# Row sums added by whole key tiles, the tiles dealt anew between VectorE and GpSimd

## The edit

One add now takes both 448-column halves of a key tile, so an accumulating add has 896 columns and waits for the second half's exponential. POOL's tiles go from 0, 1, 2, 4, 6, 8, 10 (12 adds a batch) to 3, 5, 7, 9, 10 (4 adds); DVE's from 3, 5, 7, 9, 11 (8 adds) to 0, 1, 2, 4, 6, 8, 11 (6 adds). DVE issues an add at the odd steps. POOL's rotary work, which stood behind its first two adds in batches 1 to 5, now stands ahead of them. The expert's high parts move from steps 7, 9, 12 to 10, 12, 14 and the low ones from 9, 21, 23 to 20, 22, 24 in batches 1 to 6, with similar shifts in batches 0 and 7.

```diff
-POOL_TILES = [0, 1, 2, 4, 6, 8, 10]
+POOL_TILES = [3, 5, 7, 9, 10]
 DVE_TILES = [t for t in range(KT_N) if t not in POOL_TILES]
-POOL_ADDS, DVE_ADDS = 2 * (len(POOL_TILES) - 1), 2 * (len(DVE_TILES) - 1)
+POOL_ADDS, DVE_ADDS = len(POOL_TILES) - 1, len(DVE_TILES) - 1
...
 def high_at(c):
-    return (10, 12, 14) if c == 0 else (7, 9, 12) if c < 7 else (6, 8, 10)
+    return (10, 12, 14) if c < 7 else (8, 10, 12)
 def low_at(c):
-    return (13, 21, 23) if c == 0 else (9, 21, 23) if c < 7 else (9, 12, 14)
+    return (20, 22, 24) if c < 7 else (10, 12, 14)
-def adds_after(tiles, t, j):
-    i = max(tiles.index(t), 1)
-    return 2 * (i - 1) + j + 1
+def adds_after(tiles, t):
+    return max(tiles.index(t), 1)
...
+        def pair(t):
+            return Pr[:, 2 * t % RING:2 * t % RING + 2, :]
...
-            def add(n, c, i, j):                      # POOL
+            def add(n, c, i):
...
-                pool.wait_ge(exp_done, STEPS * b + 2 * t + j + 1)
+                pool.wait_ge(exp_done, STEPS * b + 2 * t + 2)
...
-                nc.gpsimd.tensor_tensor(to, a, Pr[:, (2 * t + j) % RING, :], ALU.add).then_inc(pool_added, 1)
+                nc.gpsimd.tensor_tensor(acc_pool[c % 2], a, pair(t), ALU.add).then_inc(pool_added, 1)
...
-                for j in range(2):                    # POOL's body
-                    add(n, c, 1, j)
                 if has_rope(n, c) and not first(n, c):
                     rope(n, c + 2)
-                for i in range(2, len(POOL_TILES)):
+                for i in range(1, len(POOL_TILES)):
                     if i == len(POOL_TILES) - 1 and has_rope(n, c):
                         low(n, c + 2)
-                    for j in range(2):
-                        add(n, c, i, j)
+                    add(n, c, i)
...
-                nc.vector.tensor_tensor(to, a, Pr[:, (2 * t + j) % RING, :], ALU.add).then_inc(dve_added, 1)
+                nc.vector.tensor_tensor(acc_dve[c % 2], a, pair(t), ALU.add).then_inc(dve_added, 1)
...
-                    if k >= 2 and (k - 2) // 2 in DVE_TILES:      # DVE's body
-                        add(n, c, (k - 2) // 2, k % 2)
+                    if k >= 3 and k % 2 == 1 and (k - 3) // 2 in DVE_TILES:
+                        add(n, c, (k - 3) // 2)
```

More of the change, by code:

```diff
@@ L368, in low @@
                     .then_inc(k_lo_ready, 1)
-            def add(n, c, i, j):
+            def add(n, c, i):
                 b = 2 * n + c
                 t = POOL_TILES[i]
-                pool.wait_ge(exp_done, STEPS * b + 2 * t + j + 1)
-                to = acc_pool[c % 2][:, j, :]
+                pool.wait_ge(exp_done, STEPS * b + 2 * t + 2)
                 if i == 1:
-                    a = Pr[:, (2 * POOL_TILES[0] + j) % RING, :]
+                    a = pair(POOL_TILES[0])
                 else:
-                    a = to
-                    pool.wait_ge(pool_added, POOL_ADDS * b + 2 * (i - 1) + j - 1)
-                nc.gpsimd.tensor_tensor(to, a, Pr[:, (2 * t + j) % RING, :], ALU.add).then_inc(pool_added, 1)
+                    a = acc_pool[c % 2]
+                    pool.wait_ge(pool_added, POOL_ADDS * b + i - 1)
+                nc.gpsimd.tensor_tensor(acc_pool[c % 2], a, pair(t), ALU.add).then_inc(pool_added, 1)
             pool.wait_ge(in_cs, 32)
@@ L527, in body @@
                         act.wait_ge(pv_done, KT_N * bb + kk // 2 + 1)
-                        t, j = kk // 2, kk % 2
+                        t = kk // 2
                         if t in POOL_TILES:
-                            act.wait_ge(pool_added, POOL_ADDS * bb + adds_after(POOL_TILES, t, j))
+                            act.wait_ge(pool_added, POOL_ADDS * bb + adds_after(POOL_TILES, t))
                         else:
-                            act.wait_ge(dve_added, DVE_ADDS * bb + adds_after(DVE_TILES, t, j))
+                            act.wait_ge(dve_added, DVE_ADDS * bb + adds_after(DVE_TILES, t))
                     nc.scalar.activation(Pr[:, k % RING, :], ST[k % 3][0:KP, 0:HALF], ACT.Exp, scale=1.0 / QS)\
@@ L652, in maxima, with add @@
                 nc.vector.tensor_scalar(mx16[:], mx[:], 1.0 / QS, None, ALU.mult).then_inc(mx16_ready, 1)
-            def add(n, c, t, j):
+            def add(n, c, t):
                 b = 2 * n + c
@@ L659, in add @@
                     return
-                dve.wait_ge(exp_done, STEPS * b + 2 * t + j + 1)
-                to = acc_dve[c % 2][:, j, :]
+                dve.wait_ge(exp_done, STEPS * b + 2 * t + 2)
                 if i == 1:
-                    a = Pr[:, (2 * DVE_TILES[0] + j) % RING, :]
+                    a = pair(DVE_TILES[0])
                 else:
-                    a = to
-                    dve.wait_ge(dve_added, DVE_ADDS * b + 2 * (i - 1) + j - 1)
-                nc.vector.tensor_tensor(to, a, Pr[:, (2 * t + j) % RING, :], ALU.add).then_inc(dve_added, 1)
+                    a = acc_dve[c % 2]
+                    dve.wait_ge(dve_added, DVE_ADDS * b + i - 1)
+                nc.vector.tensor_tensor(acc_dve[c % 2], a, pair(t), ALU.add).then_inc(dve_added, 1)
             def merge(n, c):
```

## The program it belongs to

```python
kv_rope = kv_c * cos[None] + _rotate_half(kv_c) * sin[None]
q_r = jnp.einsum('bshq,hqr->bhsr', q_big, W_qr)
k_r = jnp.einsum('bld,hdr->bhlr', kv_rope, W_kr)
scores = jnp.einsum('bhsr,bhlr->bhsl', q_r, k_r)
attn = jax.nn.softmax(scores, axis=-1)          # 8 x 16 x 56 rows of 1500
ctx_c = jnp.einsum('bhsl,bld->bhsd', attn, kv_rope)
...
x = x + attention
x = x + experts(layernorm(x))                   # shared expert + 7 routed, top 3
```

## The kernel as it stood

| what | before |
|---|---|
| median of 3 runs (lowest to highest) | 390.68 us (388.41 to 393.31) |
| the profiled execution: its own time, its span | 392.02 us, 390.2 us |
| busy PE / DVE / ACT / POOL | 339.4 / 276.3 / 197.8 / 193.6 us |
| mean granted TensorE clock | 0.969 |
| POOL row-sum adds L381, 96 of 448 columns | 123.9 us |
| DVE row-sum adds L667, 64 of 448 columns | 60.2 us |
| DVE reductions for the maxima L643, 168 | 105.5 us |

### One profiled run, no edit

How to read it: one execution, slowest core, us unless ns; L and a number is a source line. 1 busy time by engine, 2 the same in 40 slices (tenths; PEclk the granted TensorE clock), 3 DMA queues, 4 the chain that set the end, 5 groups by cost and what they waited for, 6 DMA issues and landing times.

```text
span 390.2 us, 6480 instructions
## 1 busy us (share of the span) xinstructions
PE 339.4 (87%) x2034; PEld 193.9 (50%) x2034; DVE 276.3 (71%) x475; ACT 197.8 (51%) x406; POOL 193.6 (50%) x154
## 2 busy tenths in 40 slices
PE   7781769598989889999999969998999999699996
PEld 6650334133434333445443434443335559499995
DVE  0534597259959949977987996997994586265754
ACT  2442836245746626565476464563775554244431
POOL 9100292576559867728947986864546420000000
PEclk9997899699999969999999999999999999899999
DMA  8995346830135331640731732335252703300000
GB/s 211 297 246 166 127 141 166 188 110 0 55 87 17 47 102 6 21 122 20 26 91 49 23 84 57 12 12 142 10 24 74 23 2 13 14 0 2 25 2 24
DMA packets 16350, 27.70 MB, mean 71 GB/s; under 512 B 5114, under 2 KB 11770, under 8 KB 16196
## 3 DMA queue, kind: packets, MB, share of 16 engines
q1 hardware_dynamic: 16324, 27.37, 37.9%
HBM read 17.99 MB, written 0.46 MB: 47 GB/s over the span
## 4 chain that ended last, share of the span: by engine, by line
PE 48%; DVE 20%; DMA 15%; issue 6%; SPq 5%; ACT 3%; POOL 1%; DVEq 0%; ACTq 0%; POOLq 0%
PE bank L951 13%; DVE mx_part L643 8%; PE bank L1058 6%; PE bank L1087 6%; PE bank L926 5%; DMA G<-in_w_exp 5%; PE bank L1088 5%; DVE G L667 5%; DMA cs<-in_sin 4%; PE bank L970 4%; PE bank L1072 4%; DMA Q_hi<-W 3%; DMA recip<-recip_row 2%; SPq L241 2%; DVE Q_lo L717 2%
## 5 line engine op out<-in xcount | busy, mean ns | idle before, releaser
L381 POOL TENSOR_TENSOR G<-G 125x448 f32<-125x448 f32 x96 | 123.9, 1316 | 53.1 <-ACT G L533 53.0
L533 ACT ACTIVATE G<-bank 125x448 f32<-125x448 f32 x192 | 99.6, 544 | 86.7 <-PE bank L1088 82.9
L643 DVE TENSOR_REDUCE mx_part<-bank 128x1 f32<-128x500 f32 x168 | 105.5, 669 | 35.0 <-PE bank L926 34.7
L951 PE MATMUL bank<-G,V 125*64 125x448 f32 x384 | 85.2, 566 | 0.0
L926 PE MATMUL bank<-K_both,Q_hi 128*128 128x500 f16 x168 | 63.0, 386 | 23.6 <-DVE mx_part L643 18.5
L1087 PE MATMUL bank<-Q_hi,K_both 128*125 128x448 f16 (+1 forms) x192 | 71.3, 371 | 2.4 <-ACT G L533 1.2
L1088 PE MATMUL bank<-Q_lo,K_hi 128*125 128x448 f16 (+1 forms) x192 | 68.4, 356 | 0.0
L667 DVE TENSOR_TENSOR G<-G 125x448 f32<-125x448 f32 x64 | 60.2, 962 | 4.7 <-ACT G L533 4.7
L1087 PEld LDWEIGHTS bank<-Q_hi,K_both 128*125 128x125 f16 x192 | 26.3, 137 | 38.8 <-issue 23.5
L926 PEld LDWEIGHTS bank<-K_both,Q_hi 128*128 128x128 f16 (+1 forms) x168 | 16.3, 98 | 58.2 <-DVE mx_part L643 37.9
L356 POOL TENSOR_TENSOR roped<-kv,cs 125x768 f32<-125x768 f32 x7 | 12.6, 1806 | 64.9 <-DMA V<-roped 64.9
(11 more groups left out here) (110 smaller groups left out, 346.3 us busy)
## 6 DMA issues: line engine op xcount, KB each, us to landing
G<-in_w_exp SPq DMA_DIRECT2D x8, 768.0 KB, 8.5
kv<-in_ctx SPq DMA_DIRECT2D x8, 375.0 KB
V<-roped SPq DMA_DIRECT2D x8, 375.0 KB
W<-in_wq SPq DMA_DIRECT2D x4, 512.0 KB, 11.9
W<-in_wo SPq DMA_DIRECT2D x1, 2048.0 KB, 21.1
recip<-recip_row SPq DMA_DIRECT2D x16, 112.0 KB, 7.9
W<-in_kcq SPq DMA_DIRECT2D x2, 768.0 KB, 9.5
K_hi<-K_both SPq DMA_DIRECT2D x8, 187.5 KB, 8.7
```

Source lines behind the costliest of these rows:

```text
L381: nc.gpsimd.tensor_tensor(to, a, Pr[:, (2 * t + j) % RING, :], ALU.add).then_inc(pool_added, 1)
L533: nc.scalar.activation(Pr[:, k % RING, :], ST[k % 3][0:KP, 0:HALF], ACT.Exp, scale=1.0 / QS)\
L643: nc.vector.tensor_reduce(mx_part[:, r, q:q + 1], MX[(c + i) % 2][:, 0:MXC], X_AXIS, ALU.max).then_inc(mx_read, 1)
L951: last = nc.tensor.matmul(PV[64 * j:64 * j + 64, 0:HALF], V[c % 2][:, t, :], Pr[:, (2 * t + j) % RING, :], start=(t == 0), stop=(t == KT_N ...
```

## Forecast, written ahead of the run

Three engines were taken as close to bounding the attention stage, TensorE first (28.1 of 30 us busy). About 1.2 us won per batch out of 1.9, 8 to 9 us over seven batches, gave 382 us, range 373 to 393.

## On the chip

Slower: a run takes 4.2% more time than it did.

The changed kernel takes 408.17 us, the median of 4 runs (405.89 to 409.4), beside 390.87 us of before: ratio 1.0419, 95% interval 1.0373 to 1.0465, 17.3 us slower. The profiled execution of after took 408.17 us with a span of 406.3 us.

The account below looks back on a forecast made before the run.

Parts of the forecast that it names:

- POOL would be relieved by about 7 us a batch: Attention stage: POOL's 12 adds of 448 columns become 4 of 896, 16.7 us falling to some 10 us a batch.
- A whole-tile add on DVE would take 1.55 us: DVE's row-sum adds: 6 of 896 columns at 1.55 us, 9.3 us a batch, for 7.6 us before.
- the 1.2 us of the forecast: DVE's work per batch: adds cost 1.7 us more, with perhaps 0.5 us back on the split.
- The split would get cheaper: DVE's three split parts of 1.291 us: perhaps 0.5 us back a batch, if POOL slows those as well.
- The later split steps would take away ACT's wait for the weight DMA: ACT in the attention stage: later expert splits remove a wait of 1.6 us a batch that blocks exponentials.
- DVE would need 27 of 30 us and stay just under TensorE: Attention stage: DVE's busy time rises from 26.1 to about 27 us of 30, below TensorE's 28.1.
- About 1.2 us won per batch: Sum for the attention stage: about 1.2 us won per batch, 8 to 9 us over seven batches.
- the 1.9 us that TensorE seemed to leave free: Attention stage: TensorE is busy 28.1 of 30 us, leaving at most about 1.9 us of every 30 to win.
- A whole add between two reductions may delay the maxima: TensorE's wait for the maxima, 4.4 us in 2.9 batches, stays or grows with a whole-tile add between reductions.
- The strongest way to the other side: DVE's adds stay at 1.9 us and delay the maxima; about 32 us a batch, 398 us; slower: chance 0.09.

## Review

### Why the prediction was wrong

The main cause, shown by runs: VectorE (DVE) set the pace of the attention stage, and the change made it stand longer behind GpSimd's (POOL's) wide adds. A VectorE instruction that met one of GpSimd's did not get through before that one had ended: each of the 19 long adds of VectorE in the changed kernel ended 0.95 us after a GpSimd instruction. With POOL's adds cut to 8 of 448 columns the changed kernel took 386.5 us and the kernel before, cut alike, 382.1 us. So POOL's adds cost 21.7 us after and 9.4 us before, and about 12 of the 17 us lost go with them. In the changed kernel no engine's wait for what they deliver shows.

The length of POOL's adds and the new dealing did this together. With POOL's adds only split into halves again the changed kernel took 396.6 us, 11.5 us less. With whole-tile adds on both engines but the old dealing, the kernel took 392.7 us, as before within the noise. DVE's own work in the adds grew as well, from 64 x 0.607 = 39 us to 48 x 1.077 = 52 us, and its standing from some 37 to 50 us.

DVE's busy time and the time rise together over the eight kernels, but for the order of the last two. Standing is worked out as busy less count times the shortest, over adds, merge, ctxT, scalings of the maxima and splits:

| kernel | DVE busy us | of it standing, about | time us |
|---|---|---|---|
| before, POOL's adds nearly empty | 245.1 | 8 | 382.13 |
| changed, POOL's adds nearly empty | 259.6 | 10 | 386.52 |
| before | 276.3 | 37 | 390.87 |
| before with whole-tile adds only | 277.1 | 39 | 392.69 |
| changed, POOL's adds in halves | 281.6 | 33 | 396.64 |
| changed | 298.4 | 50 | 408.17 |
| changed, old split steps | 303.5 | 56 | 415.34 |
| changed, maxima ahead of tile 8's add | 306.3 | 57 | 412.38 |

- *POOL would be relieved by about 7 us a batch.* The size was near: its adds went from 123.9 to 74.2 us, 6.2 us a batch. But it brought no time. POOL's idle time grew instead (its waits for the exponentials from 53.0 to 72.3 us, for the V transfer from 64.9 to 103.6 us).
- *A whole-tile add on DVE would take 1.55 us.* This is the first step that failed. The shape alone takes 1.08 us, and the adds took 1.67 us in the mean and 1.85 us in the very stretch that the price was read from, so 10.0 to 11.1 us a batch for the 9.3 assumed. The estimate took it that a POOL that is busy less slows DVE less. But a DVE instruction that met one of POOL's ended only behind it, and POOL's adds had become 2.07 us long at their shortest, for 1.12 us before.
- *The other DVE instructions were left out of the sum.* At the end of a batch POOL's key split and its last add now fell on DVE's maxima scaling and on the context product (ctxT). These two groups took 10.4 and 15.6 us for 4.2 and 7.7 before, 14.1 us more. In all DVE's busy time grew by 2.8 us a batch, for the 1.2 us of the forecast.
- *The split would get cheaper:* right. Its low parts went from 24.8 to 18.3 us, 0.8 us a batch.
- *The later split steps would take away ACT's wait for the weight DMA:* right. It went from 10.4 to 0.8 us, and with the old steps put back it is 15.8 us and the changed kernel took 415.3 us, 7.2 us more.
- *DVE would need 27 of 30 us and stay just under TensorE.* This is the step that decided the sign. In the stretch from 190 to 220 us DVE was busy 28.4 us and TensorE 25.0. Over the eight batches, from the first scaling of the maxima to the last, TensorE did the same work as before, 199.7 us busy for 198.5, in 232 us for 220. Nor had TensorE's 28.1 busy us of 30 been the limit alone: the kernel before gained 9.4 us when POOL's adds were nearly empty.
- *About 1.2 us won per batch:* no terms add up to it; it was taken as a part of the 1.9 us that TensorE seemed to leave free. Between the same two scalings a batch took 33.2 us in the mean, and 31.5 us before: 1.7 us lost.
- *A whole add between two reductions may delay the maxima:* named, but no term of the sum stands for it, and the 4.4 us read for it was the wait for the reductions; that for the final maxima was 0.7 us over the whole kernel. TensorE's waits for the reductions and the final maxima together went from 19.2 to 31.3 us. Moving the maxima ahead of that add removed 15.4 us of wait at one place, 13.4 us came back at another, and the kernel took 412.4 us: here a wait that was only moved saved nothing.
- *The strongest way to the other side* named DVE setting the pace with contended adds, at 398 us; slower by over 2% had a chance of 0.09. It was 10 us short. It had the adds at 1.9 us, more than the mean of 1.67 us measured, and left out the other instructions that stood.

Open is why the swapped order was 4 us slower and not equal; its splits meet POOL again (28.8 us for 18.3), which was read from the trace and not tested by itself. Open too is what makes up the 4.4 us that stay with POOL's adds nearly empty, and how far DVE's larger own share of the adds made the same standing cost more. And 2.2 us of the loss lie ahead of the first row-sum add, where the mean granted TensorE clock was 0.87 in the changed kernel's profile and 0.95 before; no run tests that.

### What to carry to other kernels

Work that moves from GpSimd to VectorE doesn't by itself part the two, as long as their instructions meet: look at the shortest and the mean of a VectorE instruction (here 1.08 and 1.67 us for the add, with a median of 1.08), and where the mean is far above, price the new dealing by collisions, each as long as what is left of GpSimd's instruction. Before widening GpSimd's instructions, look at what VectorE runs in the same moment: here GpSimd's adds in halves were worth 11.5 us with the new dealing, and with the old one whole adds cost nothing that was seen. Before a wait at one place is called the loss, ask whether its engine sets the pace: here the wait came back at the next place.

### What the runs showed of the hardware

An instruction of seven elements per partition can stand for over a microsecond: the scaling of the maxima took 0.17 us free and 1.40 us behind POOL's key split, in six batches out of eight at 1.40 or 1.41 us. The profile books this standing as busy time, so DVE at 298 us held some 50 us of waiting, worked out as busy less count times the shortest: adds 28.3, ctxT 10.6, scaling 9.0, splits 2.1 us (before, with 1.6 us in the merge: 37 us). What tells standing from work is the end: over all of the changed kernel each long add of VectorE ended 0.94 to 0.96 us, each long ctxT 0.48 to 0.49 us and each long scaling 0.03 us after an instruction of GpSimd. GpSimd stands too: six of its seven key splits took 2.48 us and ended 1.49 to 1.50 us after an add of VectorE, and the seventh took 1.64 us.

For the same 896-column add POOL needs 2.07 us at its shortest and DVE 1.08 us, a ratio of 1.92. The Trainium skill gives 1.96 for an fp32 `tensor_tensor` add of 2,048 columns, in "GPSIMD Engine Reference", section "Performance versus the Vector engine"; the trace comes near it.
